# The top-2 gate chain in per-block links that read PSUM, and new places for a chunk's jobs

## What was changed

- The gate chain (top2) has 13 links in place of 19, at half steps (Q_LINK: an even number is ahead of the scan of step number/2, an odd one behind it). It reads the logits from PSUM and leaves l2 there too. Where a link compares or multiplies with one value per row, it is now four instructions, one per block of 8 columns, with that value as a per-partition scalar. The last addition goes to GpSimd (join_gates), and the exponential to four small ones on ScalarE. The bank of the turned logits is held up to link 6.
- The gate bias is one column, added by ScalarE as it copies the logits; one load stands in place of four.
- The places of most jobs, the steps at which their results are taken (the TAKE_ constants) and the banks are other ones. Four MoE jobs and two of the projections are in three parts, the others in one or two as before.
- The decay's exponential waits for its own block of dt rather than for all four.

```diff
-Q_XNT = ((0,), (1,))
-Q_YG = ((3,), (6,), (12,), (15,))
-Q_GT = (21,)
-Q_XC = ((5, 6), (14, 15), (16, 17), (21, 22))
-Q_Z = ((7, 8), (10, 11), (19, 20), (24, 25))
-Q_LOGIT = (17, 18)
+Q_XNT = ((0,), (0,))
+Q_YG = ((3,), (5,), (10,), (11,))
+Q_GT = (16,)
+Q_XC = ((6, 7), (14, 15), (17, 18, 19), (21, 22))
+Q_Z = ((6, 7, 9), (10, 11), (21, 22), (24, 25))
+Q_LOGIT = (19, 20)
 Q_LOGIT_TURN = (30,)
-Q_OUT = ((27, 28), (36, 37), (38, 39), (43, 44))
-Q_XD = (31, 32, 33, 34)
-Q_BC = (38,)
-Q_DT = ((39,), (41,), (47,), (53,))
-Q_DUT = ((53,), (56,))
+Q_OUT = ((27, 28), (34, 36), (36, 38), (42, 44))
+Q_XD = (29, 31, 32, 33)
+Q_BC = (40,)
+Q_DT = ((37,), (41,), (45,), (53,))
+Q_DUT = ((53,), (54,))
 Q_DUT_LATE = ((1,), (10,))
-Q_MOE = ((2, 3), (4, 5), (12, 13), (23, 24), (29, 30), (41, 42), (46, 47), (48, 49), (49, 50), (50, 51), (54, 55), (56, 57), (58, 59), (59, 60), (60, 61), (61, 62))
-
-Q_ACC = (39, 7)
-Q_GATE_Y = (4, 7, 13, 16)
+Q_MOE = ((1, 2, 3), (4, 5, 6), (12, 13), (23, 28), (27, 29), (40, 41), (46, 48), (47, 48, 49), (50, 51), (51, 52), (54, 55), (54, 56), (56, 57), (58, 59, 60), (59, 61), (61, 62))
+
+Q_ACC = (37, 7)
+Q_GATE_Y = (4, 8, 14, 23)
 Q_EDGE = (17, 18, 19, 20, 21)
-Q_EDGE_ADD = 25
-Q_SILU = 29
-Q_TOP2 = tuple(range(32, 45))
-Q_E2 = 48
-Q_SHARE = (50, 51, 52, 53, 54, 55)
-Q_STATS = (24, 25, 26, 27)
-Q_AGGR = 31
-Q_NORM = 32
-Q_LOAD_X, Q_STORE_C, Q_LOAD_RES = 6, 38, 48
+Q_EDGE_ADD = 24
+Q_SILU = 30
+Q_LINK = (66, 68, 69, 70, 71, 72, 73, 76, 90, 92, 93, 98, 108)
+Q_GATE_POOL = 49
+Q_E2 = 40
+Q_STATS = (16, 26, 27, 27)
+Q_AGGR = 28
+Q_NORM = 27
+TAKE_XN, SPLIT_XN, TAKE_XC, FIRST_TAP, LAST_TAPS, TAKE_Z = 2, 1, 2, 1, 3, 3
+TAKE_LOGIT, TAKE_XD, SPLIT_XD, TAKE_BC, TAKE_DT, TAKE_DUT, TAKE_GT = 2, 3, 3, 1, 3, 2, 6
+CLAMP, LN, MAX, TIMES_U = 2, 6, 6, 8
+TAKE_YG, TAKE_OUT, TAKE_MOE = 1, 1, 1
+Q_LOAD_X, Q_STORE_C, Q_LOAD_RES = 0, 46, 61
...
-BANK = {**numbered(XNT, (0, 2)), (LOGIT, 0): 3, (LOGIT_TURN, 0): 3, **numbered(XC, (2, 0, 2, 3)),
-        (XDBL, 0): 1, (BC, 0): 3, **numbered(DELTA, (1, 3, 1, 3)), **numbered(DUT, (2, 1)), **numbered(DUT_LATE, (1, 0)),
-        (GT, 0): 0, **numbered(YG, (0, 0, 2, 1)), **numbered(OUT, (0, 0, 2, 2)), **numbered(Z, (3, 1, 1, 1)),
-        **numbered(MOE, (3, 1, 3, 2, 2, 0, 0, 2, 3, 0, 0, 2, 0, 1, 2, 3))}
+BANK = {**numbered(XNT, (0, 2)), (LOGIT, 0): 3, (LOGIT_TURN, 0): 3, **numbered(XC, (2, 1, 2, 1)),
+        (XDBL, 0): 1, (BC, 0): 2, **numbered(DELTA, (1, 3, 1, 3)), **numbered(DUT, (2, 0)),
+        **numbered(DUT_LATE, (1, 0)), (GT, 0): 0, **numbered(YG, (2, 0, 3, 0)), **numbered(OUT, (3, 0, 2, 2)),
+        **numbered(Z, (3, 1, 3, 0)), **numbered(MOE, (3, 1, 3, 2, 0, 0, 2, 0, 2, 0, 1, 2, 0, 1, 2, 3))}
...
+            def join_gates(f):
+
+                pool.wait_ge(gate_chain, f.count(N_GATE, N_GATE - 1))
+                pool.tensor_tensor(gw[:, 0, :, :], gw[:, 2, :, :], gw[:, 3, :, :], ALU.add).then_inc(gate_chain, 1)
 
...
-                if q == Q_LOGIT[-1] + 3:
+                if q == Q_LOGIT[-1] + TAKE_LOGIT:
                     bank = take(f, (LOGIT, 0))
-                    act.copy(logitT[:], bank[0:NE, :]).then_inc(logit_ready, 1)
+                    act.activation(logitT, bank[0:NE, :], ACT.Identity, bias=b_gate[0:NE, :]).then_inc(logit_ready, 1)
...
                 if q == Q_E2:
-                    act.wait_ge(gate_chain, f.count(N_GATE, len(Q_TOP2)))
-                    act.activation(gs[:, 4, :], gs[:, 3, :], ACT.Exp).then_inc(e2_ready, 1)
+                    act.wait_ge(gate_chain, f.count(N_GATE, N_TOP2))
+                    for t in range(TB):
+                        act.activation(gs[:, 4, t:t + 1], gs[:, 0, t:t + 1], ACT.Exp, bias=gs[:, 2, t:t + 1],
+                                       scale=-1.0).then_inc(e2_ready, 1)
...
-                if q == 0:
-                    act.wait_ge(dt_ready, ck.count(DT, DT))
+                if m % NSTATE == 0:
+                    act.wait_ge(dt_ready, ck.count(DT, k + 1))
...
-            def top2(f, q):
-
-
-                if q not in Q_TOP2 + Q_SHARE:
-                    return
-                n = (Q_TOP2 + Q_SHARE).index(q)
-
-                def wide_of(col):
-                    return gs[:, col, :].unsqueeze(2).to_broadcast([P, TB, NE])
-
-                lg, eq, r, k1, l2, k2 = (gw[:, i, :, :] for i in range(6))
-                if n == 0:
+            def top2(f, link):
+
+
+                bank = bank_of((LOGIT_TURN, 0))
+                lg = bank[:, 0:TB * NE].rearrange("p (t e) -> p t e", t=TB)
+                l2 = bank[:, TB * NE:2 * TB * NE].rearrange("p (t e) -> p t e", t=TB)
+                r1, r2, k1, k2 = (gw[:, i, :, :] for i in range(4))
+                best, first1, second, first2, e2, total, share = (gs[:, i, :] for i in (0, 1, 2, 3, 4, 5, 6))
+
+                def after(links):
+                    wait(dve, gate_chain, f.count(N_GATE, links))
+
+                if link == 0:
                     dve.wait_ge(front_filled, front_count(f, (LOGIT_TURN, 0)))
-                    wait(dve, e2_ready, f.count(1))
-                wait(dve, gate_chain, f.count(N_GATE, n))
-                if n == len(Q_TOP2):
-                    dve.wait_ge(e2_ready, f.count(1, 1))
-                if n == N_GATE - 1:
-
-                    wait(dve, gT_ready, f.count(1, -1))
-                logits = bank_of((LOGIT_TURN, 0))[:, 0:TB * NE].rearrange("p (t e) -> p t e", t=TB)
-                links = (
-                    lambda: dve.tensor_tensor(lg, logits, b_gate[:], ALU.add),
-                    lambda: dve.tensor_reduce(gs[:, 0, :], lg, AX_X, ALU.max),
-                    lambda: dve.tensor_tensor(eq, lg, wide_of(0), ALU.is_equal),
-                    lambda: dve.tensor_tensor(r, eq, prio[:].to_broadcast([P, TB, NE]), ALU.mult),
-                    lambda: dve.tensor_reduce(gs[:, 1, :], r, AX_X, ALU.max),
-                    lambda: dve.tensor_tensor(k1, r, wide_of(1), ALU.is_equal),
-                    lambda: dve.scalar_tensor_tensor(l2, k1, -BIG, lg, ALU.mult, ALU.add),
-                    lambda: dve.tensor_reduce(gs[:, 2, :], l2, AX_X, ALU.max),
-                    lambda: dve.tensor_tensor(eq, l2, wide_of(2), ALU.is_equal),
-                    lambda: dve.tensor_tensor(r, eq, prio[:].to_broadcast([P, TB, NE]), ALU.mult),
-                    lambda: dve.tensor_reduce(gs[:, 1, :], r, AX_X, ALU.max),
-                    lambda: dve.tensor_tensor(k2, r, wide_of(1), ALU.is_equal),
-                    lambda: dve.tensor_tensor(gs[:, 3, :], gs[:, 2, :], gs[:, 0, :], ALU.subtract),
-
-                    lambda: dve.tensor_scalar(gs[:, 5, :], gs[:, 4, :], 1.0, None, ALU.add),
-                    lambda: dve.reciprocal(gs[:, 6, :], gs[:, 5, :]),
-                    lambda: dve.tensor_tensor(gs[:, 7, :], gs[:, 4, :], gs[:, 6, :], ALU.mult),
-                    lambda: dve.tensor_tensor(eq, k1, wide_of(6), ALU.mult),
-                    lambda: dve.tensor_tensor(r, k2, wide_of(7), ALU.mult),
-                    lambda: dve.tensor_tensor(gates[:, f.part, :, 0:NE], eq, r, ALU.add),
-                )
-                assert len(links) == N_GATE
-                links[n]().then_inc(gate_chain, 1)
+                    wait(dve, e2_ready, f.count(TB))
+                    after(0)
+                    dve.tensor_reduce(best, lg, AX_X, ALU.max).then_inc(gate_chain, 1)
+                elif link == 1:
+                    after(1)
+                    for t in range(TB):
+                        dve.scalar_tensor_tensor(r1[:, t, :], lg[:, t, :], best[:, t:t + 1], prio[:, 0, :],
+                                                 ALU.is_equal, ALU.mult).then_inc(gate_chain, 1)
+                elif link == 2:
+                    after(5)
+                    dve.tensor_reduce(first1, r1, AX_X, ALU.max).then_inc(gate_chain, 1)
+                elif link == 3:
+                    after(6)
+                    for t in range(TB):
+                        dve.tensor_scalar(k2[:, t, :], r1[:, t, :], first1[:, t:t + 1], -BIG,
+                                          ALU.is_equal, ALU.mult).then_inc(gate_chain, 1)
+                elif link == 4:
+                    after(10)
+                    dve.tensor_tensor(l2, lg, k2, ALU.add).then_inc(gate_chain, 1)
+                elif link == 5:
+                    after(11)
+                    dve.tensor_reduce(second, l2, AX_X, ALU.max).then_inc(gate_chain, 1)
+                elif link == 6:
+                    after(12)
+                    for t in range(TB):
+                        dve.scalar_tensor_tensor(r2[:, t, :], l2[:, t, :], second[:, t:t + 1], prio[:, 0, :],
+                                                 ALU.is_equal, ALU.mult).then_inc(gate_chain, 1)
+                elif link == 7:
+                    after(16)
+                    dve.tensor_reduce(first2, r2, AX_X, ALU.max).then_inc(gate_chain, 1)
+                elif link == 8:
+                    after(17)
+                    dve.wait_ge(e2_ready, f.count(TB, TB))
```

(96 more changed lines are left out.)

## The computation

```python
h = xn @ fc1_w.T + fc1_b
xc, z = split(h @ in_proj_w.T)
u = silu(causal_conv4(xc) + conv_b)
dt_low, Bm, Cm = split(u @ x_proj_w.T)
dt = softplus(dt_low @ dt_proj_w.T + dt_proj_b)
# for every t:  hstate = exp(dt*A)*hstate + (dt*u)*B;  y = sum_n hstate*C
y = (y + u*D) * silu(z)
attn = (y @ out_proj_w.T) @ fc2_w.T + fc2_b

gates = softmax(xn @ Wg + bg)
topk_gates, topk_idx = top_k(gates, 2); topk_gates /= sum(topk_gates)
ffn = sum_k topk_gates[k] * (xn @ We[topk_idx[k]] + be[topk_idx[k]])
out = x + attn + ffn
```

## Where the time went without the edit

| | before |
|---|---|
| three runs, median | 4026.58 us |
| profiled execution | 4031.79 us, span 4030.0 us |
| PE, DVE busy | 3707.4 us, 3691.7 us |
| POOL, ACT busy | 3657.7 us, 3305.2 us |
| gate chain on VectorE, 19 links of a chunk | 8.5 us, the sum of their means from 1000 to 3000 us |
| mean granted clock of TensorE | 0.992 |

### Its profile

How to read it: one execution, slowest core, us unless ns; L and a number is a source line. 1 busy time by engine, 2 the same in 40 slices (tenths; PEclk the granted TensorE clock), 3 DMA queues, 4 the chain that set the end, 5 groups by cost and what they waited for, 6 DMA issues and landing times.

```text
span 4030.0 us, 92878 instructions
## 1 busy us (share of the span) xinstructions
PE 3707.4 (92%) x24616; PEld 3072.4 (76%) x24616; DVE 3691.7 (92%) x4936; ACT 3305.2 (82%) x6297; POOL 3657.7 (91%) x4442
## 2 busy tenths in 40 slices
PE   4899999999999999999999999999999999999998
PEld 2777777777777777777777777777777777777777
DVE  2999999999999999999999999999999999999996
ACT  2988888888888887888878888888888888888885
POOL 1899999999999999999999999998999999999997
PEclk8999999999999999999999999999999999999999
DMA  2222222222222222223222222222222222222222
GB/s 68 74 80 84 86 86 80 87 78 86 84 82 87 79 84 83 87 79 88 80 83 85 83 85 81 81 86 84 80 88 79 86 84 85 82 83 81 80 83 66
DMA packets 210661, 331.03 MB, mean 82 GB/s; under 512 B 25449, under 2 KB 78194, under 8 KB 210082
## 3 DMA queue, kind: packets, MB, share of 16 engines
q1 hardware_dynamic: 210082, 324.37, 26.2%
HBM read 306.46 MB, written 17.83 MB: 80 GB/s over the span
## 4 chain that ended last, share of the span: by engine, by line
PE 58%; issue 15%; POOL 11%; DVE 10%; ACT 3%; DVEq 1%; POOLq 0%; SPq 0%; DMA 0%; ACTq 0%
PE ps_j L1108 26%; PE ps_x L1226 16%; PE ps_a L1237 13%; POOL prod L681 6%; DVE h L1050 5%; POOL xb L695 2%; PE ps_j L1197 2%; DVE u L978 1%; POOL wide L666 1%; DVE xnT L996 1%; DVE acc L1038 1%; POOL dt L659 1%; ACT dA L857 1%; ACT xb L834 1%; POOL state L704 1%
## 5 line engine op out<-in xcount | busy, mean ns | idle before, releaser
L681 POOL TENSOR_TENSOR prod<-h,c_wide 128x512 f32<-128x512 f32 x2048 | 2638.6, 1293 | 249.6 <-DVE h L1050 164.0
L1050 DVE TENSOR_TENSOR_SCAN h<-dA,state,ps_x 128x512 f32<-128x512 f32 x2048 | 2586.5, 1270 | 232.8 <-PE ps_x L1226 148.7
L857 ACT ACTIVATE dA<-dt,A 128x512 f32<-128x512 f32 x2048 | 1468.0, 717 | 146.8 <-DVE h L1050 126.3
L834 ACT ACTIVATE xb<-duT,bc 128x256 f32<-128x256 f32 x3072 | 1431.5, 499 | 110.6 <-PE ps_x L1226 108.9
L1226 PE MATMUL ps_x<-ident,xb 128*128 128x128 f32 x8192 | 1255.8, 276 | 161.8 <-DVE h L1050 72.9
L1226 PEld LDWEIGHTS ps_x<-ident,xb 128*128 128x128 f32 x8192 | 975.8, 141 | 549.1 <-issue 194.5
L1237 PE MATMUL ps_a<-ident,prod 128*128 128x128 f32 x8192 | 1210.2, 273 | 25.3 <-ACT yT L847 24.6
L1237 PEld LDWEIGHTS ps_a<-ident,prod 128*128 128x128 f32 x8192 | 954.8, 141 | 32.0 <-issue 31.2
L1108 PE MATMUL ps_j<-w_exp,xnT 128*128 128x512 f32 x3072 | 924.1, 417 | 0.8 <-ACT duT L820 0.8
L1108 PEld LDWEIGHTS ps_j<-w_exp,xnT 128*128 128x128 f32 x3072 | 520.6, 190 | 67.6 <-ACT duT L820 1.1
L1108 PE MATMUL ps_j<-xnT,w_xz 128*128 128x512 f32 x1536 | 482.8, 423 | 22.7 <-DVE xnT L996 20.3
(11 more groups left out here) (125 smaller groups left out, 2533.0 us busy)
## 6 DMA issues: line engine op xcount, KB each, us to landing
c_wide<-c_rows SPq DMA_DIRECT2D x1024, 256.0 KB, 3.1
xin<-in_L_attn_x_dram SPq DMA_DIRECT2D x32, 512.0 KB, 4.8
acc<-in_L_attn_x_dram SPq DMA_DIRECT2D x32, 512.0 KB, 4.2
out_dram<-acc SPq DMA_DIRECT2D x128, 128.0 KB, 1.7
h<-in_L_attn_in_proj_w_dram SPq DMA_DIRECT2D x1, 1024.0 KB
dt<-in_L_ffn_We_dram SPq DMA_DIRECT2D x1, 1024.0 KB
u<-in_L_ffn_We_dram SPq DMA_DIRECT2D x1, 1024.0 KB
c_rows<-small SPq DMA_DIRECT2D x32, 32.0 KB, 2.6
```

Source lines behind the costliest of these rows:

```text
L681: pool.tensor_tensor(prod[:, PROD_SLOT[i], :], h[:, m % H_SLOTS, kk, :], c_wide[:, C_SLOT[m], :], ALU.mult).then_inc(prod_ready, 1)
L834: act.activation(xb[:, XB_SLOT[m], t, :], duT[:, t, half * HD:(half + 1) * HD], ACT.Identity, scale=bc[:, ck.part, t, n:n + 1]).then_inc(x ...
L857: act.activation(dA[:, q % DT, :], dt[:, ck.part, k, :], ACT.Exp, scale=A[:, k, n:n + 1]).then_inc(dA_ready, 1)
L1050: dve.tensor_tensor_scan(h[:, m % H_SLOTS, kk, :], dA[:, q % DT, :], ps_x[X_SLOT[q]][:], state[:, slot_before(ck), n, k:k + 1], ALU.mult, ...
```

## A guess before measuring

No single engine was taken to bound the kernel; where engines have slack, the order of waits does. 4026.6 - 27 (gate chain) - 3 (bias load) - 10 (moved places) = 3986.6; predicted 3987 us, 8 in 10 between 3930 and 4045.

## Measured

Run time went up by 4.4%.

The changed kernel takes 4207.51 us (median of four runs, 4196.0 to 4213.1) against 4026.74 us: ratio 1.0445, 95% interval 1.0422 to 1.0469. It is 181 us slower, where 3987 us was forecast.

What follows compares the result with a forecast made beforehand.

Steps and rivals of the forecast that it cites:

- Small VectorE instructions over SBUF wait for GpSimd's long multiply: VectorE's old gate chain: two-input links over SBUF seemed to wait, 1.09 us for 4 columns against 0.16 for a reduction.
- Five groups that still read only SBUF may each wait once, some 0.5 us: New gate chain on VectorE: 31 small instructions make 4.3 us; with one estimated wait per group, about 6.8 us a chunk.
- the main term: VectorE's gate chain gets shorter by 1.7 us a chunk, 54 us over 32 chunks if all were on the path.
- Half of the chain's time counts, since it runs partly where TensorE is full: Gate chain: of the 54 us saved on VectorE, 27 us was counted as kernel time.
- The moved places bring 10 us: Moved jobs close some of TensorE's 9 us idle a chunk: 0.3 us a chunk, 10 us, the least certain term.
- One load in place of four at the start gives 3 us: Kernel start, where TensorE waits 27.5 us for the last bias load: one broadcast load may give 3 us.
- The strongest way to the other side: Gate chain: 16 per-block multiplies each wait 0.5 us or more for GpSimd, ending near 4065; slower by over 0.2% had 0.22.

## Looking back

### Why the prediction was wrong

The main cause of the slowdown: three of the chain's links and its last one became four tensor_scalar instructions each that read only SBUF, and each of those can wait for GpSimd, which is nearly always in an instruction, to end one. The chain grew from 8.5 to 13.9 us of VectorE a chunk, in a place where the scan, and behind it TensorE, had no slack. When link 3 alone read its operand from PSUM, with the same four instructions at the same steps, each took 0.22 us in place of up to 2.32, and the kernel 4052.2 us in place of 4207.5. When the four-fold links were made one wide instruction each (two for one of them), the chain took 7.3 us a chunk and the kernel 3961.9 us, some 70 us less than before the change, where 40 had been forecast: the rest of the change was a gain.

Point by point:

- *Small VectorE instructions over SBUF wait for GpSimd's long multiply.* Right for tensor_tensor and tensor_scalar; reductions and the reciprocal over SBUF took 0.14 to 0.18 us before and after. The 4-column multiply of before that took 1.09 us started at 1056.38 and ended at 1057.47, and GpSimd's multiply ended at 1057.45.
- *"Five groups that still read only SBUF may each wait once, some 0.5 us".* This step failed. The wait was charged to the group, but each instruction of a group can pay it: between two of them GpSimd starts its next instruction. In one chunk the four of link 3 took 1.32, 2.32, 0.22 and 0.22 us. The 0.5 us came from no row either; the multiply just named, 1.09 us where a small instruction took 0.14, had waited for some 0.95. The groups took 3.87 us (link 3), 0.71 (the one with a single instruction), 2.56, 1.64 and 2.95 us a chunk, 11.7 us together, where some 5 us had been allowed for them (17 instructions of 0.14 us and five waits of 0.5 us). The chain was put at 6.8 us and measured 13.9, so the sign of the main term was wrong: over 32 chunks 173 us more VectorE time in place of 54 us less.
- *Half of the chain's time counts, since it runs partly where TensorE is full.* Wrong in this place. TensorE was full from 1064 to 1074 us, but 3.81 us was more than its queued work could cover: in the next 4 us it was busy 0.77 us. Against the old chain in the same new places (8.1 us a chunk) the new one took some 187 us more of VectorE and cost the kernel about 225 us: more than the whole, not half.
- *The granted clock was not in the sum.* Behind the gap TensorE ran some 6.8 us at half clock in each chunk looked at. With 18 idle-time matmuls put into the gap, link 3 as slow as before and the clock mostly kept, the kernel took 4145.7 us in place of 4207.5: some 62 of the 181 us came back with the clock, net of what the matmuls themselves cost.
- *The moved places bring 10 us.* Right in sign with the old gate chain, and too small: with the old gate chain in the new places the kernel took 3982.3 us, 50 us less than the kernel before timed beside it (4031.8). Under the new chain it turned into a loss: with the old places put back the kernel took 4192.3 us, some 15 us less than with the new ones.
- *One load in place of four at the start gives 3 us.* The wait for the last load went from 27.5 to 25.0 us. Right, and small.
- *The strongest way to the other side* was the right mechanism, named with its price: each of the 16 per-block instructions waits, the chain grows to some 11 us, the kernel to 4065 us. It was held the less likely case. Its size fell short because the waits of neighbours came to more than 0.5 us and because the clock was left out.

The parts do not add up exactly: the chain costs 160 us with the old places and about 225 us with the new ones, since it depends on what GpSimd is doing at each link's step and on how long TensorE can go on without a scan. In the old places link 3 waits little, and links 9 and 10, on both sides of one scan, leave TensorE idle for 4.73 us in its stead.

### What to carry to other kernels

Where GpSimd is busy nearly all the time, price a small tensor_scalar or tensor_tensor of VectorE that reads only SBUF at least by the rest of GpSimd's current instruction, not by its columns, and price it again for every further such instruction in a row; the reductions and the reciprocal here did not wait. Fewer and wider ones wait less often, and an operand kept in PSUM took the wait away; splitting one into four by blocks can multiply it (1.49 us for one wide link 3, 3.87 for four). And ask of any stall whether TensorE then runs dry, since the clock it loses is paid for after the stall is over.

### What was not expected of the hardware

- VectorE got one turn in an unbroken run of four GpSimd instructions: the first of link 3's four ended behind the first of them, the second only behind the fourth, 2.32 us after it began. Single instructions of 8 columns took up to 2.59 us, twice as long as GpSimd's longest common instruction (1.29 us). So one instruction can wait for more than one of GpSimd's.
- A tensor_scalar with its data input in PSUM and its output in SBUF took 215 to 228 ns in all 68 records; the same one from SBUF took 217 to 2318 ns.
- Behind a stretch of 4 us in which TensorE worked 0.77 us the granted clock went to half for some 6.8 us, though VectorE was busy 3.86 of the 4. In the same place with 18 matmuls put in, TensorE worked 3.10 of 4 us (1057 to 1061) and the clock stayed at 1.00.
